# A new fixed order for the steps of two threads on every engine, in the first phase of an eight-layer kernel

**Profile.** How to read it: one execution, slowest core, us unless ns; L and a number is a source line. 1 busy time by engine, 2 the same in 40 slices (tenths; PEclk the granted TensorE clock), 3 DMA queues, 4 the chain that set the end, 5 groups by cost and what they waited for, 6 DMA issues and landing times.

```text
span 1541.8 us, 19555 instructions
## 1 busy us (share of the span) xinstructions
PE 1316.4 (85%) x6744; PEld 960.6 (62%) x6744; DVE 1119.3 (73%) x2692; ACT 556.5 (36%) x1343; POOL 336.8 (22%) x288
## 2 busy tenths in 40 slices
PE   3589986898768987799779999998979797978998
PEld 2246653565445754376668888887464646567887
DVE  6897678776788677968477777777565647467776
ACT  1254453363444642364322322322424241412222
POOL 0121012011111001210345454460010101045451
PEclk9799998999999998899889999998999999979999
DMA  9500000000000000000371111110000000001100
GB/s 299 179 8 1 1 1 1 8 0 1 1 0 8 1 1 0 1 1 1 79 191 41 51 42 50 51 46 6 4 4 4 4 4 4 1 1 51 51 20 27
DMA packets 59381, 48.03 MB, mean 31 GB/s; under 512 B 6896, under 2 KB 56464, under 8 KB 58672
## 3 DMA queue, kind: packets, MB, share of 16 engines
q1 hardware_dynamic: 59312, 47.15, 10.4%
HBM read 46.09 MB, written 1.05 MB: 31 GB/s over the span
## 4 chain that ended last, share of the span: by engine, by line
PE 73%; DVE 18%; ACT 5%; issue 2%; POOL 1%; DMA 1%; SPq 0%; DVEq 0%; ACTq 0%; POOLq 0%
PE bank L659 54%; PE bank L835 7%; PE bank L997 4%; ACT pairs L1064 2%; PE bank L820 2%; PE bank L990 1%; DVE pairs L546 1%; PE bank L785 1%; PE bank L684 1%; DVE pairs L1341 1%; DVE pairs L1334 1%; DVE pairs L1335 1%; PE bank L976 1%; DVE pairs L1497 1%; DVE pairs L1512 1%
## 5 line engine op out<-in xcount | busy, mean ns | idle before, releaser
L659 PE MATMUL bank<-parts 128*128 128x512 f32 (+1 forms) x2400 | 428.3, 341 | 20.4 <-DVE arena L1686 11.9
L659 PEld LDWEIGHTS bank<-parts 128*128 128x128 f32 x2400 | 375.7, 193 | 72.8 <-DVE arena L1686 12.8
L594 POOL TENSOR_TENSOR pairs<-pairs,neg_half 128x1 f32<-128x1 f32 x104 | 60.2, 578 | 846.5 <-DVE pairs L1342 846.5
L659 PE MATMUL bank<-arena,pairs 128*128 128x512 f32 (+3 forms) x640 | 221.8, 493 | 24.4 <-ACT pairs L1064 16.5
L1064 ACT ACTIVATE pairs<-bank 128x512 f32<-128x512 f32 (+4 forms) x272 | 144.0, 553 | 259.0 <-PE bank L659 67.4
L659 PE MATMUL bank<-pairs 128*128 128x128 f32 (+1 forms) x704 | 171.6, 386 | 32.5 <-DVE pairs L546 20.4
L1718 DVE SCALAR_TENSOR_TENSOR x_sb<-bank,arena,x_sb 128x256 f32<-128x256 f32 x400 | 165.8, 476 | 20.8 <-PE bank L659 19.4
L659 PEld LDWEIGHTS bank<-arena,pairs 128*128 128x128 f32 (+1 forms) x640 | 110.8, 181 | 108.7 <-issue 67.8
L659 PEld LDWEIGHTS bank<-pairs 128*128 128x128 f32 x704 | 99.5, 202 | 69.5 <-issue 53.4
L562 POOL TENSOR_TENSOR parts<-arena,ones 128x768 fp32r<-128x768 f32 x50 | 93.2, 1865 | 200.5 <-PE bank L659 192.7
L1211 ACT ACTIVATE pairs<-bank 128x512 f32<-128x512 f32 x100 | 59.9, 599 | 195.8 <-PE bank L659 195.8
(11 more groups left out here) (175 smaller groups left out, 1649.0 us busy)
## 6 DMA issues: line engine op xcount, KB each, us to landing
arena<-L_ffn_weg SPq DMA_DIRECT2D x32, 128.0 KB, 2.2
arena<-L_ffn_weu SPq DMA_DIRECT2D x32, 128.0 KB, 2.3
arena<-L_ffn_wed SPq DMA_DIRECT2D x32, 128.0 KB, 2.4
arena<-L_ffn_W SPq DMA_DIRECT2D x2, 1024.0 KB, 5.8
arena<-ctx SPq DMA_DIRECT2D x16, 128.0 KB, 2.3
arena<-L_xattn_Wq SPq DMA_DIRECT2D x1, 2048.0 KB, 13.8
arena<-L_xattn_Wo SPq DMA_DIRECT2D x1, 2048.0 KB, 18.2
arena<-L_ffn_wq SPq DMA_DIRECT2D x1, 2048.0 KB, 11.0
```

The lines of the kernel that those rows point to most:

```text
L594: ins = pool.tensor_tensor(w.st[:, 2:3], w.st[:, 1:2], neg_half[:, 0:1], ALU.pow)
L659: ins = pe.matmul(o, l, r, start=(k == 0), stop=(k == len(pairs) - 1))
```

**Old kernel.**

| | before |
|---|---|
| time, median of 3 runs | 1545.43 us (1545.02 to 1546.62) |
| profiled execution, its own time | 1543.62 us |
| span of that execution | 1541.8 us |
| mean granted TensorE clock | 0.947 of full speed |
| TensorE (PE) busy | 1316.4 us, 85% of the span |
| VectorE (DVE) busy | 1119.3 us, 73% |
| ScalarE (ACT) busy | 556.5 us, 36% |
| GpSimd (POOL) busy | 336.8 us, 22% |

**Computes.**

```python
x = x + L0_xattn(layernorm(x), ctx, mask, ...)   # 16 heads of 16; exp clipped; projection, layernorm
x = x + L0_ffn(layernorm(x), ...)                # quantised in blocks of 32 to 8 bits: 256 -> 1024 -> gelu -> 256
x = x + L1_xattn(layernorm(x), ctx, ...)         # 16 query heads on 4 key heads of 128, normalised heads
x = x + L1_ffn(layernorm(x), ...)                # causal attention with rotary positions, 16 heads of 128,
                                                 # then 32 experts and a shared one
...                                              # L2 and L3: attention, a wide layer, 16 experts
```

**Modification.** The diff, without the strings of phase 2, which are context lines:

```diff
     pe=(
-        "1110111110111011100000000000111110101111111000111101001110111011100101111110100101010000001111010011"
-        "1010110111000100110100111110101100101100000000010100000001000010100111111111111010111111111010011110"
-        "1101000110010001001011100011000100011101101001001101001110101111100110000000000001010000000000000011"
-        "1111111110011111111101100110100010110100111010100101000000111101001011101101110010000100111111110011"
-        "0010110000000001010000000000000011100111110001101000110110010111111001000100010001001011011010000001"
-        "001011000001111100011100111011100010",
+        "1110001111011110101100000000110011100101101101101001111100111011111100001011111110101010001100111001"
+        "1111010111000110010100111111011010001100000000001010000001000010101011111111110110111111111000111010"
+        "0010100011010100010000001101110011101011001110011001010011111100110010110000000000011000000000000011"
+        "1111111110011111111111011001100001010010110001001000000000101100001010101101011011100100011000110010"
+        "1000111001111010111000000000001111101011111110001010111000100110111000001100010001001011110101010101"
+        "000011010110010001100011000100011101",
...
     dve=(
-        "1111100111011001100110010111111001010111111000010100111101010110010010110101001010100100011010011100"
...
+        "1101101000111101011001101001111110010100000011101101000000111010110001101110101110110110001000111001"
...
     act=(
-        "1101111011000000111101101011111101110011111001111000010000111000100011100011111101111100000110110101"
...
+        "1100111101010000111000101101101111011011011100011100110101000011100110011011111101111010001011101001"
...
     pool=(
-        "1100111000111111000000110011111100011011011011000000001111110000101101110011000000111111000000111110"
-        "100000110010",
+        "1010111000101011110000110011111100011011011011000000001111110000101011110101000000111000111000111111"
+        "000000110001",
```

More of the change, by code:

```diff
@@ L52 @@
     dve=(
-        "1111100111011001100110010111111001010111111000010100111101010110010010110101001010100100011010011100"
[L54 to L58, removed]
+        "1101101000111101011001101001111110010100000011101101000000111010110001101110101110110110001000111001"
+        "1011101111111010001010110101110001111001001101111110110100010010111111000011011110010101110110101001"
+        "0011100100000011010000101000100100001000011011111010000110110101110010101101001101111101011010010010"
+        "1110000110100110111010111100100100110110101100010000000101010000100000010010110001101010100110100000"
+        "0110111111001001101001011001100101111110010101111101000001101111010101010100101100100100101000101000"
+        "00000011101010111000110101100010010001001101",
         "0001010000000001111111111100000101111001010001001001011001000001111111111100000101111001010001001001"
@@ L62 @@
     act=(
-        "1101111011000000111101101011111101110011111001111000010000111000100011100011111101111100000110110101"
-        "0000000010101000010011111111111101111011011101001000110001100001100011100010011011101100110110010100"
-        "0000000010101000000111111111101101011111101110000100000000111000100011100011111101110001100011110100"
-        "1000000010101000000100110101111100111001000011101110011000010000001000011010010111000111000111111000",
+        "1100111101010000111000101101101111011011011100011100110101000011100110011011111101111010001011101001"
+        "0000000010011000010011111111111101111011011101000000000001011000010011001110111101111100001010110101"
+        "0000000010011000000111111111101101011111111010001000000000000000100011011111101001110001100010000110"
+        "0011101011000000111101101011111011100110110100001100001100001000001011111101001001100100010100000111",
         "1000110000000000010111011111011010101111000111000000000000111011111101101010111100011100000000000110"
```

**Estimate beforehand.** The fixed order, with the chains between TensorE and VectorE, was taken to bound phase 1. 15 us returned from three waits less 5 us for new ones gives 10 us off 1545.4: 1535 us, range 1514 to 1551 us.

**Outcome.** The kernel needs nearly the same time, 0.28% less.

| | before | after |
|---|---|---|
| time, median of 20 runs | 1545.54 us | 1541.81 us |
| ratio, 95% interval | | 0.9972 (0.9964 to 0.9980) |
| profiled execution, its own time | 1543.62 us | 1539.78 us |
| span of that execution | 1541.8 us | 1537.9 us |
| mean granted TensorE clock in it | 0.947 | 0.940 |

The ratio is a gain of 4.3 us on 1545.5 (3.1 to 5.6), the two medians differ by 3.7 us; 10 us were forecast. Here are two windows of the changed kernel, with the columns of the earlier trace rows. The first window is the whole of phase 1, the second the stretch in which the first fronts of both threads meet.

What follows compares the result with a forecast made beforehand.

Steps and rivals of the forecast that it cites:

- Only phase 1 changes.: Phase 1, 35 to 755 us of the trace, is all that changes; phase 2 and the experts stay as they are.
- Neither engine alone sets the end, the fixed order does.: Phase 1: TensorE idles 124.8 us and VectorE 167.2 us of 720, so the order and chains between them set the end.
- A third of three waits comes back, 15 us, less 5 us for new waits.: TensorE's waits on VectorE for lines 546, 1397 and 1572, 46.7 us: about a third returns, less new waits, gaining 10 us.
- The strongest way to the other side: one more stretch as poor as that of the first fronts, 15 us.: Phase 1: a stretch like 120 to 180 us becomes like 60 to 120 us, costing 15 us; kernel ends at 1560 us.

**Why 4 us and not 10.**

The forecast was 1535 us, 10 us less than before, in a range of 1514 to 1551; measured were 1541.8. The direction was right, the size was not, and the direction did not come by the sum that was forecast, as shown below.

The main cause: the new order gains about 9 us behind the first turn (the first of the four sequences of each thread) and gives back about 5 us in it. With the old order kept up to 216 us and the new one behind, the kernel took 0.9943 of the time of before (0.9927 to 0.9959), 8.8 us less; with the old order kept only between 65 and 216 us it took 0.9935 (0.9922 to 0.9948), 10.0 us less. The whole change took 0.9972, 4.3 us less, and the change with the old order kept only up to 65 us 0.9970.

*"Only phase 1 changes."* Right: phase 1 ends 3.8 us earlier in the profiled executions (751.4 for 755.2 us), what follows takes 786.5 us for 786.6.

*"Neither engine alone sets the end, the fixed order does."* Borne out in so far as the order moves the time: the same instructions in six new orders, the changed kernel's among them, took between 0.9935 and 1.0016 of the time.

*"A third of three waits comes back, 15 us, less 5 us for new waits."* This step failed, in both terms; both shares were assumed and not read from a row. The three waits on VectorE (for lines 546, 1397 and 1572) fell from 46.7 to 38.8 us, 7.9 and not 15. One of them, the wait of line 748 for the quantised rows of line 1397, grew from 13.2 to 19.3 us. Four other waits on VectorE (of lines 737, 684, 785 and 719) grew from 26.9 to 37.2 us, 10.3 and not 5. By these two terms alone the change would have lost 2.4 us, so that it was faster all the same is in part luck. Counted by runs instead of waits, the first turn costs 4.5 and 5.4 us in two pairs of kernels (2.5 in a third) and the rest returns a net 9 to 10 us: there it is the return of 15 us that was put too high.

The forecast looked for its gain in TensorE's idle time alone. By the profiled pair that idle time in phase 1 stayed at 125 us, and the busy time fell from 595.23 to 591.46 us; but the second trace lacks six matmul records, which makes its busy time too short and its idle time too long. Where the records are complete, the gain is in the main idle time: with the old order kept only between 65 and 216 us, TensorE idled from the point at 65 us to the end of phase 1 for 98.4 us instead of 104.4, and was busy for 573.6 us instead of 575.2. The Trainium skill, "Trainium Kernel Development and Optimization", section "Performance Expectations", says that matmul busy time is a bad metric for how close a kernel is to roofline, because matmuls are pipelined. In this case busy time is no measure of the work either: the stretch between the points at 65 and 216 us took 127.74 us of it in the kernel before and 131.25 us in a kernel with the same order up to there, at a granted clock of 0.98 and 0.95; what pipelining does to it no run here shows.

Where it is lost can be seen in the timeline. Here is VectorE in the kernel before; the lines 1382 to 1397 with 1024 columns are the quantised layer of thread 1, which runs nearly in one piece:

```profile
69.41 1.22 DVE L1472 SCALAR_TENSOR_TENSOR pairs<-pairs 128x1024 bf16<-128x1024 f32 x1
70.66 1.22 DVE L1382 TENSOR_REDUCE pairs<-pairs 128x32 f32<-128x1024 bf16 x1
...
72.64 1.22 DVE L1391 TENSOR_TENSOR pairs<-pairs 128x1024 bf16<-128x1024 bf16 x1
73.90 0.43 DVE L1394 TENSOR_SCALAR pairs<-pairs 128x1024 bf16<-128x1024 bf16 x1
74.36 1.23 DVE L1397 SCALAR_TENSOR_TENSOR pairs<-pairs 128x1024 bf16<-128x1024 bf16 x1
```

After the change the steps of thread 0 (256 columns, and its own lines 1464 and 1468) stand ahead of these steps and between them:

```profile
74.74 0.42 DVE L1397 SCALAR_TENSOR_TENSOR pairs<-pairs 128x256 bf16<-128x256 bf16 x1
75.09 1.22 DVE L1472 SCALAR_TENSOR_TENSOR pairs<-pairs 128x1024 bf16<-128x1024 f32 x1
76.34 1.22 DVE L1382 TENSOR_REDUCE pairs<-pairs 128x32 f32<-128x1024 bf16 x1
...
78.20 1.28 DVE L1464 TENSOR_TENSOR pairs<-bank,arena 128x512 bf16<-128x512 f32 x2
79.40 1.22 DVE L1391 TENSOR_TENSOR pairs<-pairs 128x1024 bf16<-128x1024 bf16 x1
80.65 0.43 DVE L1394 TENSOR_SCALAR pairs<-pairs 128x1024 bf16<-128x1024 bf16 x1
81.00 1.22 DVE L1468 SCALAR_TENSOR_TENSOR pairs<-pairs 128x1024 f32<-128x1024 f32 x1
82.13 1.22 DVE L1397 SCALAR_TENSOR_TENSOR pairs<-pairs 128x1024 bf16<-128x1024 bf16 x1
```

Thread 1's quantised rows come 7.8 us later (the last line 1397 shown starts at 82.13 us for 74.36). Those of thread 0 come 11.8 us sooner (88.31 us for 100.09), but thread 1 is the one that has its second attention first. That attention, which feeds TensorE, comes 13.1 us later. These are the first transposes of that attention on TensorE, before and after:

```profile
94.59 1.09 PE L785 MATMUL bank<-ident,pairs 128*128 128x128 f32 x8 [1.88 <-DVE pairs L1512]
```

```profile
107.70 1.04 PE L785 MATMUL bank<-ident,pairs 128*128 128x128 f32 x8
```

Between the points at 65 and 216 us, at which both orders have issued the same steps on every engine, TensorE idles for 12.86, 11.65, 12.95 and 12.97 us in four kernels with the old order there, and for 16.16, 16.15 and 16.17 us in three with the new one. That stretch takes 140.6 to 142.9 us in the old order and 145.4 to 145.9 us in the new one. So 3.2 to 4.5 us of the loss are idle time. The busy time there, 129.3 to 129.7 us in the new order, lies within the 127.6 to 131.3 us of the old. That the loss lies in this stretch is shown; that it comes from the two quantised layers sharing VectorE is read from the timeline, and no run changed VectorE's order alone.

*"The strongest way to the other side: one more stretch as poor as that of the first fronts, 15 us."* It did not come in that form: in the first turn no full stretch became a poor one; the poor one became poorer, and the whole turn lost about 5 us, a third of that price. Between 65 and 95 us TensorE is busy for 13.13 us instead of 16.22, with the clock at 0.56 instead of 0.77. With the idle time there filled with matmuls of no use, the clock from 53.6 to 91.2 us was 0.88 instead of 0.50. TensorE was 0.46 us ahead of the changed kernel before the first of them and 0.66 us ahead at the start of the second attention (107.04 us for 107.70): up to there it was not the halved clock that cost the time. The Trainium skill, "TensorE: Matmul & The Clock Gate", section "Terms", puts the penalty at the time at reduced clock times the share of the pulses withheld; an estimate by that page is 18.8 us for these 37.6 us at half. This run does not agree: TensorE was busy for only 13.70 of the 37.6 us, and the higher clock gave back 0.2 us. Over the whole kernel the filling took 2.4 us off the median (0.9956, 0.9942 to 0.9970, for 0.9972), with intervals that overlap, so that the clock costs nothing elsewhere is not shown.

Three points stay open. The cause of the late rows was read and not tested, as said. The parts do not add exactly: 8.8 us won with the old first turn, and 2.5 us lost with the new first turn and the old order behind it, make 6.3 and not 4.3. And the gain behind 450 us (0.9958, 0.9941 to 0.9975, with the old order up to there) was not traced to single steps.

**What to carry to other kernels.**

When two fixed orders of the same steps are compared, look for points where both have issued the same steps on every engine: the times at these points split the difference, and splicing the orders there tests each part by itself. Here that turned a gain of 0.28% into one of 0.65% (0.9935, 0.9922 to 0.9948), with the old order kept between 65 and 216 us alone. A forecast that takes a share of the longest waits has to allow that another order makes waits of its own: here 10.3 us came for the 7.9 that went.

**What the runs showed of the hardware.**

The same instructions in the same order, up to 216 us, did not take the same time in every execution. Between the points at 65 and 216 us the old order took 140.6 us in the kernel before and 142.9 us in the kernel that had the new order only behind it, at a granted clock of 0.98 and 0.95. TensorE was busy for 127.74 and 131.25 us and idle for 12.86 and 11.65 us. So 2.3 us of such a stretch can differ between executions, along with the clock; a third kernel with that order took 142.9 us at 0.96. A loss of 4.9 us read from one pair of traces can be off by as much: it measured 5.4 and 4.5 us in two pairs of kernels that differ in the first turn (0.9970 less 0.9935, 0.9972 less 0.9943), and 2.5 us in a third.

Whole executions differ with the clock too. Of the changed kernel's 20, eleven had a mean granted clock of 0.935 to 0.937 and took 1541.67 to 1544.69 us, and nine had 0.940 to 0.942 and took 1536.22 to 1540.61 us, the profiled one among them. That spread is as large as the change's gain, so only medians of many executions show the gain. The kernels that differ in the order were not held at one clock, so how much of a difference in whole times comes by way of the clock is not shown.
